# Where softmax divides: the probabilities on GpSimd, or z with reciprocals spread through DRAM

**Trace summary.** How to read it: one execution, slowest core, us unless ns; L and a number is a source line. 1 busy time by engine, 2 the same in 40 slices (tenths; PEclk the granted TensorE clock), 3 DMA queues, 4 the chain that set the end, 5 groups by cost and what they waited for, 6 DMA issues and landing times.

```text
span 407.2 us, 8256 instructions
## 1 busy us (share of the span) xinstructions
PE 396.5 (97%) x2811; PEld 304.3 (75%) x2811; DVE 302.3 (74%) x1026; ACT 295.0 (72%) x823; POOL 265.4 (65%) x352
## 2 busy tenths in 40 slices
PE   7999989999999999999999999999999999999995
PEld 6888866777777877667777777777777776779885
DVE  6869498989988479998784887888659998454322
ACT  3555699887788577888883889887768889824463
POOL 5365168998999848989874889888835865511000
PEclk9999999999999999999999999999999999999999
DMA  6992000000000000000000000000051000001511
GB/s 201 267 273 64 2 1 2 2 1 2 0 2 2 0 2 2 0 2 2 1 2 0 2 2 1 2 2 0 3 159 49 2 0 2 2 0 54 163 49 47
DMA packets 23155, 13.93 MB, mean 34 GB/s; under 512 B 7053, under 2 KB 20938, under 8 KB 23114
## 3 DMA queue, kind: packets, MB, share of 16 engines
q1 hardware_dynamic: 22960, 13.34, 12.4%
q10 hardware_dynamic: 154, 0.07, 0.1%
HBM read 12.35 MB, written 1.05 MB: 33 GB/s over the span
## 4 chain that ended last, share of the span: by engine, by line
PE 82%; DVE 10%; POOL 4%; ACT 3%; issue 1%; POOLq 0%; DVEq 0%; ACTq 0%
PE bank L1247 15%; PE bank L1231 14%; PE bank L1218 14%; PE bank L1113 6%; PE bank L1102 6%; PE bank L1015 6%; PE bank L1016 4%; PE bank L1017 4%; PE bank L1265 4%; DVE prob L900 2%; ACT prob L618 2%; POOL prob L449 2%; PE bank L1256 2%; PE bank L1128 1%; PE bank L1088 1%; PE bank L1035 1%
## 5 line engine op out<-in xcount | busy, mean ns | idle before, releaser
L449 POOL TENSOR_TENSOR prob<-prob,row_rec 128x384 f32<-128x384 f32 (+3 forms) x256 | 176.4, 722 | 58.1 <-DVE row_rec L907 58.0
L618 ACT ACTIVATE prob<-prob,neg_max 128x128 f32<-128x128 f32 (+3 forms) x256 | 140.2, 549 | 30.0 <-DVE neg_max L900 30.0
L900 DVE CUSTOM_DVE_ANT_0 prob<-bank,mask 128x128 f32<-128x128 f32 (+3 forms) x256 | 109.4, 483 | 25.0 <-PE bank L1218 24.2
L1231 PE MATMUL bank<-ident,prob 128*128 128x128 f32 x640 | 85.8, 273 | 1.4 <-ACT probT L628 0.9
L1231 PEld LDWEIGHTS bank<-ident,prob 128*128 128x128 f32 x640 | 74.8, 141 | 14.6 <-ACT probT L628 1.5
L1247 PE MATMUL bank<-probT,v_sb 128*64 128x256 f32 (+3 forms) x512 | 76.0, 439 | 0.0
L916 DVE COPY probT<-bank 128x512 f32<-128x512 f32 (+1 forms) x96 | 56.2, 595 | 23.1 <-PE bank L1231 20.9
L1247 PEld LDWEIGHTS bank<-probT,v_sb 128*64 128x64 f32 x512 | 33.9, 136 | 42.8 <-issue 38.2
L628 ACT COPY probT<-bank 128x512 f32<-128x512 f32 (+1 forms) x96 | 48.4, 511 | 13.5 <-PE bank L1231 11.4
L618 ACT ACTIVATION_READ_ACCUMULATOR prob<-prob,neg_max 128x1 f32 x256 | 47.9, 187 | 0.0
L1218 PE MATMUL bank<-k_hi,q_lo 64*128 64x128 f32 (+3 forms) x256 | 44.9, 345 | 1.3 <-DVE q_lo L830 1.3
(11 more groups left out here) (110 smaller groups left out, 635.3 us busy)
## 6 DMA issues: line engine op xcount, KB each, us to landing
w_sb<-in_L_ffn_w SPq DMA_DIRECT2D x32, 256.0 KB, 5.1
out_x<-x_res SPq DMA_DIRECT2D x8, 128.0 KB, 1.8
x_res<-in_L_attn_resid_stream SPq DMA_DIRECT2D x2, 256.0 KB, 4.5
probT<-in_L_attn_W_q SPq DMA_DIRECT2D x1, 512.0 KB, 7.0
probT<-in_L_attn_W_k SPq DMA_DIRECT2D x1, 512.0 KB, 9.8
probT<-in_L_attn_W_v SPq DMA_DIRECT2D x1, 512.0 KB, 8.7
wo<-in_L_attn_W_o SPq DMA_DIRECT2D x1, 512.0 KB, 8.0
bv_row<-in_L_attn_b_v SPq DMA_DIRECT2D x1, 512.0 KB, 7.2
```

The source lines that it names most:

```text
L449: pool.tensor_tensor(chunk, chunk, row_rec[:, p % 2, s:s + 1].broadcast_to([P, P * (qi + 1)]), ALU.mult).then_inc(prob_ready, 1)
L618: act.activation(chunk, chunk, ACT.Exp, bias=neg_max[:, p % 2, s:s + 1], scale=-1.0, accum_out=row_sum[:, p % 2, s:s + 1]).then_inc(exp_do ...
L900: dve.tensor_tensor_reduce(prob[:, p % 2, h, Q_AT[qi]:Q_AT[qi] + w], src, mask[:, S - w:S], -SCALE, BIG, ALU.add, ALU.min, neg_max[:, p % ...
L1231: ins = pe.transpose(bank[:, at + (qi - key) * P:at + (qi - key + 1) * P], prob[:, p % 2, h, Q_AT[qi] + key * P:Q_AT[qi] + (key + 1) * P], ...
```

**Starting point.**

- time, median of 3: 408.65 us (408.4 to 409.15)
- the profiled execution's own time: 409.04 us
- its span: 407.2 us
- TensorE (PE) busy: 396.5 us, 97%
- its weight loads (PEld): 304.3 us, 75%
- VectorE (DVE): 302.3 us, 74%
- ScalarE (ACT): 295.0 us, 72%
- GpSimd (POOL): 265.4 us, 65%
- GpSimd's division (L449): 176.4 us in 256 instructions

**Task.**

```python
x = _layernorm(resid_stream, ln_w, ln_b)
q = jnp.einsum('bsd,hde->bshe', x, W_q) + b_q
k = jnp.einsum('bsd,hde->bshe', x, W_k) + b_k
v = jnp.einsum('bsd,hde->bshe', x, W_v) + b_v
scores = jnp.einsum('bqhe,bkhe->bhqk', q, k) * scale
scores = jnp.where(causal, scores, -jnp.inf)
pattern = jax.nn.softmax(scores, axis=-1)
z = jnp.einsum('bhqk,bkhe->bqhe', pattern, v)
attn_out = jnp.einsum('bqhe,hed->bqd', z, W_o) + b_o
```

**Modification.** The probabilities are no longer divided, and GpSimd has no such work. VectorE takes the eight reciprocals of a step's 128 rows at once. SyncE writes these 128x8 numbers to DRAM, element by element into rows, and reads each head's 512 numbers back as a row broadcast over 64 partitions. VectorE multiplies z, as it leaves its bank, with them. The transposes wait for the exponentials. ScalarE takes the first transposed bank from VectorE (except in the first and the last step) and leaves z to it; the banks now alternate between the heads, so their widths are 512, 512, 512, 512, 256, 256. probT has one buffer instead of two, and the projection weights, which were loaded into it, have a place of their own that is overlaid.

```diff
+    EVAC_BY_DVE = {0: (0, 2, 4), G - 1: (0, 2, 4)}
+    def dve_groups(g):
+        return EVAC_BY_DVE.get(g, (2, 4))
 ...
-        probT = sb("probT", [P, 2, 2, HW])
+        with ExitStack() as overlay:
+            wproj = overlay.enter_context(nc.sbuf_tensor("wproj", [P, 3, H * DH], F32))
+            const_rows = overlay.enter_context(nc.sbuf_tensor("const_rows", [NCONST, P], F32))
+        probT = sb("probT", [P, 2, HW])
+        rec_row = sb("rec_row", [P, 2, S])
+        rec_dram = nc.dram_tensor("rec_rows", [2, CPP, P], F32, kind="Internal")
 ...
+            def spread_reciprocals(g):
+                sp.wait_ge(rec_ready, g + 1)
+                if g >= 2:
+                    sp.wait_ge(rec_in, 32 * (g - 1))
+                    sp.wait_ge(z_ready, g - 1)
+                sp.dma_start(rec_dram[g % 2].rearrange("c q -> q c"), row_rec[:, g % 2, :],
+                             allow_slow_non_contiguous=True).then_inc(rec_out, 16)
+                sp.wait_ge(rec_out, 16 * (g + 1))
+                for h in range(2):
+                    sp.dma_start(rec_row[h * DH:(h + 1) * DH, g % 2, :],
+                                 rec_dram[g % 2, h * TB:(h + 1) * TB, :].rearrange("(a c) q -> a (c q)", a=1)
+                                 .broadcast_to([DH, S])).then_inc(rec_in, 16)
+            for g in range(SPLIT + 2):
+                spread_reciprocals(g)
             sp.wait_ge(out_full, B - 1)
-            for e in range(E):
+            for e in range(NW):
+                load_expert(1, e)
+            for g in range(SPLIT + 2, G):
+                spread_reciprocals(g)
+            for e in range(NW, E):
                 load_expert(1, e)
 ...
-            def divide(g, p, half):
-                pool.wait_ge(rec_ready, g * 2 + (half + 1))
-                for s in ((0, 1, 2, 3), (4, 6, 5, 7))[half]:
 ...
-                    pool.tensor_tensor(chunk, chunk, row_rec[:, p % 2, s:s + 1].broadcast_to([P, P * (qi + 1)]),
-                                       ALU.mult).then_inc(prob_ready, 1)
 ...
             # ScalarE, a step
                 if g >= 2:
-                    evac_z(*before(b, p, 2))
+                    evac_pt(*before(b, p, 1), 0)
 ...
             # VectorE
+            def normed_z(b, p):
+                g = b * NP + p
+                dve.wait_ge(pv_done, g + 1)
+                dve.wait_ge(rec_in, 32 * (g + 1))
+                if 2 <= g < SPLIT:
+                    dve.wait_ge(z_split, g - 1)
+                dve.tensor_tensor(z_staged(g) if g < SPLIT else zT[:, p, :], ZT[:], rec_row[:, g % 2, :], ALU.mult
+                                  ).then_inc(z_ready, 1)
 ...
-                for s in range(CPP - 1):
+                for s in range(CPP):
                     mask_max(b, p, s)
-                    if g == 1 and s == 3:
-                        reciprocals(0, 0, 1)
-                reciprocals(g, p % 2, 0)
-                mask_max(b, p, CPP - 1)
 ...
+                if g >= 2:
+                    normed_z(*before(b, p, 2))
                 if g >= 2 and has_v(g - 1):
                     evac_v(g - 1)
 ...
-                if g >= 2:
-                    evac_pt(*before(b, p, 1), 0)
                 if g >= 1:
-                    reciprocals(g, p % 2, 1)
+                    reciprocals(g)
 ...
             # VectorE, behind the last step
             evac_pt(B - 1, NP - 1, 0)
+            normed_z(B - 1, NP - 2)
             front_one(1, 0, 1)
             evac_pt(B - 1, NP - 1, 2)
             evac_pt(B - 1, NP - 1, 4)
             front_add(1, 0)
+            normed_z(B - 1, NP - 1)
 ...
             # TensorE
             def transposes(b, p, k):
-                h, c = k // 3, k % 3
+                h, c = k % 2, k // 2
-                pe.wait_ge(prob_ready, g * CPP + (6 if h == 0 else 8))
+                pe.wait_ge(exp_done, g * CPP + 7 + h)
```

More of the change, by code:

```diff
@@ L40, in macaron_kernel, with evacuated @@
     assert D == P and 2 * DH == P and S == 512 and MB == 2 and TB == 4 and NP == 8
+    EVAC_BY_DVE = {0: (0, 2, 4), G - 1: (0, 2, 4)}
+    def dve_groups(g):
+        return EVAC_BY_DVE.get(g, (2, 4))
+    def evacuated(g, k):
+        mine = dve_groups(g)
+        on_dve = k in mine
+        done = sum(len(dve_groups(i)) if on_dve else 6 - len(dve_groups(i)) for i in range(g))
+        return on_dve, done + sum(1 for i in range(k + 1) if (i in mine) == on_dve)
     PT_CHUNKS = [[(0, 0)], [(1, 0), (3, 384)], [(2, 0)]]
@@ L128, in macaron_kernel @@
         mask = sb("mask", [P, S])
-        const_rows = sb("const_rows", [NCONST, P])
         consts = sb("consts", [P, NCONST])
@@ L175, in macaron_kernel @@
         wo_lo = sb("wo_lo", [P, NP, D], F32R)
-        wproj = probT[:].rearrange("p a b c -> p (a b c)")[:, 0:3 * H * DH].rearrange("p (i c) -> p i c", i=3)
         hT = prob[:].rearrange("p a b c -> p (a b c)")[:, 0:2 * FC * MB * P].rearrange("p (a c t) -> p a c t", a=2, c=FC)
@@ L259, in macaron_kernel @@
         rec_ready = sem("rec_ready")
-        prob_ready = sem("prob_ready")
+        rec_out = sem("rec_out")
+        rec_in = sem("rec_in")
         pt_full = [sem("pt_full0"), sem("pt_full1")]
-        pt_evac = [sem("pt_evac0"), sem("pt_evac1")]
+        pt_evac_dve = sem("pt_evac_dve")
+        pt_evac_act = sem("pt_evac_act")
         pv_done = sem("pv_done")
@@ L441, in _ @@
                 pool.tensor_tensor(tiles, tiles, o_sb[e % 2], ALU.subtract).then_inc(resid_last, 1)
-            def divide(g, p, half):
-                pool.wait_ge(rec_ready, g * 2 + (half + 1))
-                for s in ((0, 1, 2, 3), (4, 6, 5, 7))[half]:
-                    qi, h = QI_OF[s // 2], s % 2
-                    chunk = prob[:, p % 2, h, Q_AT[qi]:Q_AT[qi] + P * (qi + 1)]
-                    pool.tensor_tensor(chunk, chunk, row_rec[:, p % 2, s:s + 1].broadcast_to([P, P * (qi + 1)]),
-                                       ALU.mult).then_inc(prob_ready, 1)
             def split_wo(part):
@@ L478, in step @@
                 g = b * NP + p
-                divide(g, p, 0)
-                divide(g, p, 1)
                 if 2 <= g < SPLIT + 2:
@@ L618, in exp_chunk @@
                 act.activation(chunk, chunk, ACT.Exp, bias=neg_max[:, p % 2, s:s + 1], scale=-1.0,
-                               accum_out=row_sum[:, p % 2, s:s + 1]).then_inc(exp_done, 1)
+                               accum_out=row_sum[:, p % 2, h * TB + qi:h * TB + qi + 1]).then_inc(exp_done, 1)
             def evac_pt(b, p, k):
                 g = b * NP + p
-                act.wait_ge(pt_full[1], g * 3 + k // 2 + 1)
-                h, c = k // 3, k % 3
+                act.wait_ge(pt_full[k % 2], g * 3 + k // 2 + 1)
+                h, c = k % 2, k // 2
                 bank = (T_BANK if g < G - 1 else T_BANK_LAST)[k]
[L628 to L635, removed]
+                act.copy(probT[:, h, PT_AT[c]:PT_AT[c] + PT_WIDTH[c]], bank[:, 0:PT_WIDTH[c]]).then_inc(pt_evac_act, 1)
             def step(b, p):
@@ L665, in _ @@
             norm_affine_one(1, 0, 0)
-            evac_z(B - 1, NP - 2)
             evac_pt(B - 1, NP - 1, 1)
@@ L670, in _ @@
             evac_pt(B - 1, NP - 1, 5)
-            evac_z(B - 1, NP - 1)
             ffn(1)
@@ L902, in mask_max, with reciprocals @@
                                          neg_max[:, p % 2, s:s + 1]).then_inc(s_masked, 1)
[L904 to L907, removed]
+            def reciprocals(g):
+                dve.wait_ge(exp_done, g * CPP + CPP)
+                dve.reciprocal(row_rec[:, g % 2, :], row_sum[:, g % 2, :]).then_inc(rec_ready, 1)
+            def normed_z(b, p):
[6 more added lines that the diff above has]
+                                  ).then_inc(z_ready, 1)
             def evac_pt(b, p, k):
@@ L913, in evac_pt @@
                 dve.wait_ge(pt_full[0], g * 3 + k // 2 + 1)
-                h, c = k // 3, k % 3
+                h, c = k % 2, k // 2
                 bank = (T_BANK if g < G - 1 else T_BANK_LAST)[k]
-                dve.tensor_copy(probT[:, p % 2, h, PT_AT[c]:PT_AT[c] + PT_WIDTH[c]], bank[:, 0:PT_WIDTH[c]]
-                                ).then_inc(pt_evac[0], 1)
+                dve.tensor_copy(probT[:, h, PT_AT[c]:PT_AT[c] + PT_WIDTH[c]], bank[:, 0:PT_WIDTH[c]]
+                                ).then_inc(pt_evac_dve, 1)
             def add_out(b):
@@ L949, in step @@
                 if g == 1:
+                    reciprocals(0)
                     evac_pt(*before(b, p, 1), 0)
@@ L1221, in scores, with wait_evacuated @@
                             ins.then_inc(s_full, 1)
+            def wait_evacuated(g, *groups):
+                for k in groups:
+                    on_dve, count = evacuated(g, k)
+                    pe.wait_ge(pt_evac_dve if on_dve else pt_evac_act, count)
             def transposes(b, p, k):
                 g = b * NP + p
-                h, c = k // 3, k % 3
+                h, c = k % 2, k // 2
                 bank = (T_BANK if g < G - 1 else T_BANK_LAST)[k]
```

(24 more changed lines are left out.)

**Effect.** Run time went up by 30.1%.

The kernel after takes 531.45 us, the median of 4 runs (530.27 to 535.5), against 408.9 us before (408.4 to 409.86): a ratio of 1.3008, 95% interval 1.2978 to 1.3037. It is slower by 30%.

The account below looks back on a forecast made before the run. The prediction took TensorE to bound the attention part, where the whole change acts. It summed 408.65 us before, minus 0.8 won, plus 0.4 lost, and a little for smaller waits, to 408.1 us, range 407.2 to 409.6.

Parts of the forecast that it names:

- TensorE bounds the attention, and its instructions stay as they are: Attention part: TensorE busy all 154.00 us from 172 to 326 us; only its waits can be won or made.
- In the same order: Attention part: the change was said to leave every matmul and transpose in place, in unchanged order.
- The route has 15 us and takes 9 to 11 us by the bound of a load of 512 KB in 2,048 pieces that lands in 7.0 us, so it stays hidden: Reciprocals through DRAM: round trip of 9 to 11 us within some 15 us between steps, so no loss.
- ScalarE's new copy, which waits for the first transposes, may delay every step, 411.5 us: Strongest way to slower: 0.1 us beyond 0.4 us slack before the scores, 29 steps; slower by over 0.2%: chance 0.22.
- 0.8 us are won in the two stretches with a layer norm, since GpSimd has no queue of divisions: Stretches at 92 and 152 us: TensorE's idle 0.32 and 0.50 us vanishes, as GpSimd gives its powers sooner.
- the opening of the attention: From 52 to 66 us: ScalarE busy 13.10 of 14 us with exponentials that stay, so no gain or loss counted.
- 0.4 us are lost behind the last step: After the last step: z's multiplication, some 0.7 us, stands ahead of the evacuation TensorE's transposes await; about 0.4 us lost.
- smaller waits: Last term of the sum: "a little" won, no place or separate size given, ending at 408.1 us.

**Why the prediction was wrong.**

The main cause of the 30% is the write of the reciprocals to DRAM. It sends 1,024 numbers as pieces of 4 bytes that lie side by side in DRAM. SyncE waits 10.8 us on average until such a write has landed, and as it handles one step's round trip after the other, it needs 13.2 us a step where TensorE needs 8.9 to 9.3 us. With this route left out (no write, no broadcasts, z multiplied by a constant) the kernel took 412.24 us in place of 531.45 us; with the pieces kept at 4 bytes and 1,024, but 64 bytes from each other (and the broadcasts reading rows of an input), 412.63 us; with pieces of 32 bytes 412.13 us.

Point by point:

- *TensorE bounds the attention, and its instructions stay as they are*: right for the kernel before, and again once the route is out of the way (397.3 us busy of a span of 410.2 us). In the changed kernel it is no longer so. "In the same order" was a misreading: the transposes alternate between the two heads now. No loss goes back to it, as the 408.96 us below show, measured with that order.
- *The route has 15 us and takes 9 to 11 us by the bound of a load of 512 KB in 2,048 pieces that lands in 7.0 us, so it stays hidden*: this is the step that failed, in two ways. The load is no bound for the write: it reads DRAM in pieces of 256 bytes, and the write puts 4-byte pieces side by side; the write alone took 12.4 us the first time, with no other transfer of the kernel under way. And latency was the wrong quantity to compare. The round trips do not overlap, so what counts is how long one holds the route against one step, not against the step and a half until its result is wanted. Even 11 us, the upper end of the estimate, would have failed that test, against 8.9 to 9.3 us. With the wait for the landing and the broadcasts given to GpSimd a step still took 11.6 us and the kernel 483.62 us: broadcasts sent 1.3 us behind the next step's write kept VectorE from z for 10.0 us.
- *ScalarE's new copy, which waits for the first transposes, may delay every step, 411.5 us* (29 times 0.1 us on the time before; on the forecast itself it would be 411.0 us): with the route left out and GpSimd kept from VectorE's layer norms the kernel takes 408.96 us, and TensorE has no wait at all in the stretch from 172 to 326 us; the delay does not exist. That the kernel without the route takes about that time, 412.24 us, has another cause.
- *0.8 us are won in the two stretches with a layer norm, since GpSimd has no queue of divisions*: the sign was wrong in the kernel as it was changed. The same lack of a queue lets GpSimd split z just when VectorE scales its tiles, and four tiles take 3.11 us in place of 1.82 us; TensorE's waits for q_lo (the low part of q, which VectorE forms behind the tiles and the next scores need) rose from 1.3 to 2.7 us where they were to fall. This costs most of the 3.3 us by which the kernel without the route is slower than before. Only when GpSimd is made to wait until VectorE has scaled its tiles do these waits fall to 0.3 us, and TensorE is busy for all of both stretches (92 to 112 and 152 to 172 us). The total, 408.96 us, is then that of before within the interval, -0.08% to +0.11%: about 1 us is won there, and part of it goes again behind the last step and in the opening of the attention, where the prediction counted nothing and TensorE's waits at the first transposes are 1.4 us in place of 1.1 us.
- *0.4 us are lost behind the last step*: about right. TensorE's waits there are 0.7 us in place of 0.4 us, with the route left out. The last step of the sum, from 408.25 to 408.1 us for "smaller waits", had no row behind it.

The Trainium skill, page "DMA: Bandwidth & Descriptors", section "Rules for kernel authors", says that a strided last dimension becomes one descriptor for each element and advises making it contiguous. The trace agrees with the first part: DMA packets rose by 38,399, nearly 1,200 a step, of which 1,024 are the write's numbers. Its section "Specifications" says that below 512 bytes the DMA engine reads, modifies and writes. By size alone that rule does not order the runs: a write in pieces of 4 bytes took 10.8 us or 2.4 us, by their distance in DRAM, and it stays open whether the read and write behind such pieces is the mechanism. The rules also say that issuing from several engines gives no bandwidth, as all share the same 16 DMA engines. No run here tests that: while the first slow write was awaited these engines were busy for a share of 0.03, so bandwidth was not what was short, and the gain to 483.62 us with GpSimd as the second issuer came from another order of waiting.

**What to carry to other kernels.**

Before a value goes through DRAM in every step of a loop, compare the time for which one round trip holds its queue with the time of one step; the slack until the value is wanted is the second test. Price a transfer by one of its own direction, piece size and layout, and don't let a write to DRAM consist of single numbers side by side, each as a piece of its own: a distance of 64 bytes took such a write from 10.8 to 2.4 us here, and pieces of 32 bytes took it to 1.2 us. When an engine is relieved, look at what it now does earlier and beside whom: work that used to stand behind a queue can meet another engine's critical work.

**What the runs showed of the hardware.**

A write of 1,024 pieces of 4 bytes to DRAM kept SyncE waiting 10.8 us on average with the pieces side by side, 2.4 us with 64 bytes between their starts, and 1.2 us as 128 pieces of 32 bytes with the same content. At the first write the pieces themselves occupied the DMA engines in the first two cases for the same 0.9 us (share 0.52); the rest of the slow write's time, 10.7 us, passed with the engines at a share of 0.03. Two broadcasts of 128 KB from GpSimd's queue let VectorE go on 3.5 us after they were sent where the last slow write had gone out 7.5 us earlier, and after 10.0 us where it had gone out 1.3 us earlier.

VectorE's scaling of a 128x128 tile in SBUF takes 0.34 us alone (335 to 356 ns in all 40 of one group when GpSimd was kept away). Beside GpSimd's division, which multiplies a tile by a column, it took up to 0.65 us in two such groups of four, and beside GpSimd's operations on two tiles up to 1.36 us. The Trainium skill, page "GPSIMD Engine Reference", section "Specifications", says that GpSimd shares its SBUF interfaces with VectorE and that they contend for some VectorE instructions. The timelines agree, with 3.11 us against 1.11 us for four tiles; which mode VectorE's instruction ran in no run shows.
